# All projections of an attention and mixture-of-experts block as one plain float32 multiply each, in place of three products of rounded and remainder halves

## The chip, the cores and the metric

One Trainium2 chip, of which the program uses one core. The core has five engines that run their own instruction queues in order and signal each other with semaphores: PE (matrix multiply, with PEld for its weight loads), DVE (vector), ACT (scalar activation), POOL (GpSimd) and SP, which here only starts transfers. The metric is the device time of one execution in microseconds (us), as the median of the runs shown.

## The reference, cut to what matters

```python
x = L0_attn_x                                        # 16 sequences x 256 tokens x 128
h = _layernorm(x) * (1 + ca) + sa                    # modulation from c
x = x + ga * attention(h)
h = _layernorm(x) * (1 + cb) + sb
x = x + gb * experts(h)

# attention (one head of 128)
q = silu(h @ wq); k = sigmoid(h @ wk); v = h @ wv; f = 1 - k
# gated linear scan over the 256 tokens with decay f, read out by q
gate = sigmoid(h @ wg1 @ wg2)
out = layernorm(scan * gate) * norm_w @ wo

# experts: 8 experts, hidden 256, the two best per token
hid_e = relu(h @ W1[e] + b1[e])
out = sum_e score_e * (hid_e @ W2[e] + b2[e])        # score_e is 0 outside the best two
```

The projections that this case is about are `h @ wq`, `h @ wk`, `h @ wv`, `h @ (wg1 @ wg2)`, `h @ W1[e]` and `(score_e * hid_e) @ W2[e]`. The kernel runs every token through all eight experts and weighs their hidden rows with the scores.

## The kernel before, in words

The 4096 tokens are cut into 8 groups of 512. A round works on three groups at once: the front of group g+1 (first normalization, keys, queries, values and gate), the scan and output of group g ("attention"), and the experts of group g-1. There are ten rounds, from -1 to 8. Round -1 has a front only, round 0 front and attention, rounds 1 to 6 all three, round 7 attention and experts, round 8 experts only. Rounds 1 to 6 are a loop of three passes with two rounds in its body (`Fori`, L235), so that after rounds 2 and 4 every engine branches back.

The order of work in a round is written out by hand in `ORDER` (L23), `FIRST_ORDER` (L38) and `LAST_ORDER` (L45). Each engine walks through the same list and issues its own part of each step, in order. The steps of the attention are `diag`, `level` 1 to 7, `cross`, `mix` (the scan, as triangular products that are doubled level by level), `norm2`, `out`, `norm3`, `route`. Between two levels DVE multiplies `qk` by the decay (L667), and PE cannot begin the next level before that. The steps of the experts are, for each expert i: `up` (PE, two halves of 128 hidden rows, L898), `relu` (ACT, L457), `spread` (PE spreads the expert's scores over 128 partitions, L890), `weigh` (DVE multiplies hidden by scores, L709), `round` (ACT makes the rounded copy of the weighted rows, L463), `rest` (POOL for one half, DVE for the other, makes the remainder, L360 and L717), `down` (PE, L908), and at the end `final`, `back` and `add`.

A projection is a `split_product` (L757): both operands exist as a rounded copy `_hi` and a remainder `_lo` in the type `F32R`, and three matmuls are added up in PSUM, hi by hi, hi by lo, lo by hi. The copies of the activations are made in each round: `hT_hi` on ACT (L404) and `hT_lo` on POOL (L349) for the front, `h2_hi` on ACT (L448) and `h2_lo` on DVE (L705) for `up`, `w_hid_hi` on ACT and `w_hid_lo` on POOL and DVE for `down`. Those of the weights are made once: `w_in` (L408, L512), `w1` (L344, L478), `w2` (L358, L482). All other matmuls (levels, `cross`, `mix`, `out`, `route`) are plain float32 already, and the transposes too; `spread` and `bias` are one `F32R` matmul each.

## Time and profile before

| | before |
|---|---|
| time, median of 3 runs (lowest to highest) | 455.11 us (454.3 to 455.4) |
| span of the profiled execution | 450.7 us |
| PE busy, matmuls | 377.6 us (84%), 1961 records |
| PE busy, weight loads (overlapping) | 307.3 us (68%) |
| DVE busy | 357.6 us (79%), 832 |
| ACT busy | 229.2 us (51%), 386 |
| POOL busy | 153.9 us (34%), 152 |
| DMA | 7.40 MB, nearly all in the first two of 40 slices |

The span is that of one execution taken by the profiler; the time of a run is about 4.4 us longer, which lies around the span (start and end of the program). Times inside the trace count from the span's start. Matmul records overlap, because the end of one is modelled and reaches beyond the start of the next; the pace of PE is read from the starts. In a row, `x8` counts instructions, `[4.36 <-DVE qk L667]` is idle time of the engine before the row and what ended it, and PEclk is the share of full speed that PE's clock was granted.

### The profile page before, as it was taken

How to read it: one execution, taken by the hardware profiler on the slowest of the kernel's cores; microseconds unless marked ns; L12 is line 12 of the kernel's file. 1: busy time of each engine (PE TensorE's matmuls, PEld its weight loads, DVE VectorE, ACT ScalarE, POOL GpSimd, SP SyncE). 2: the span in 40 equal slices, each digit the busy share in tenths (PEclk: the TensorE clock that was granted, in tenths of full speed). 3: DMA queues.
4: the chain of work that ended last, by engine and by line, in shares of the span. 5: the costliest groups of instructions: out<-in, count | busy, mean ns of one | idle time of the engine just before them, and what ended most of it. 6: DMA issues, size and time to landing. Idle time of an engine off the chain costs nothing.

```text
span 450.7 us, 6444 instructions
## 1 busy us (share of the span) xinstructions
PE 377.6 (84%) x1961; PEld 307.3 (68%) x1961; DVE 357.6 (79%) x832; ACT 229.2 (51%) x386; POOL 153.9 (34%) x152
## 2 busy tenths in 40 slices
PE   4647779997999885997999886998999889977894
PEld 3536669776777664776777675876787678755672
DVE  3583366989999894889999894988999899797583
ACT  1521234575556553475556453475556556444672
POOL 2450250454035321354035331353125432233252
PEclk9975666999999897999999897998999899989999
DMA  7200000000000001000100001000010000000000
GB/s 212 94 0 1 0 24 2 0 2 0 24 24 2 1 1 49 0 0 0 31 16 0 1 0 49 0 0 0 12 35 0 0 1 23 1 0 1 25 1 23
DMA packets 11451, 7.40 MB, mean 16 GB/s; under 512 B 744, under 2 KB 10784, under 8 KB 11424
## 3 DMA queue, kind: packets, MB, share of 16 engines
q1 hardware_dynamic: 11280, 6.72, 5.0%
q10 hardware_dynamic: 144, 0.39, 0.2%
q8 instruction: 8, 0.13, 0.1%
q14 instruction: 19, 0.16, 0.1%
HBM read 5.01 MB, written 2.10 MB: 16 GB/s over the span
## 4 chain that ended last, share of the span: by engine, by line
PE 39%; DVE 37%; issue 11%; POOL 7%; ACT 4%; DVEq 1%; POOLq 0%; ACTq 0%
PE sum_ps L734 8%; PE pC L734 8%; PE hid_ps L734 6%; DVE x2n L555 5%; PE pA L734 5%; POOL w_hid_lo L362 5%; DVE qk L667 4%; DVE w_hid_lo L719 3%; DVE weighted L714 3%; PE pB L734 3%; PE pD L734 2%; DVE stat L543 2%; PE spread_ps L734 2%; DVE decay L562 2%; POOL rstd L326 2%
## 5 line engine op out<-in xcount | busy, mean ns | idle before, releaser
L362 POOL TENSOR_TENSOR w_hid_lo<-weighted,w_hid_hi 128x512 fp32r<-128x512 f32 x64 | 91.0, 1430 | 148.0 <-ACT w_hid_hi L466 147.8
L461 ACT ACTIVATE hid<-hid_ps,b1T 128x512 f32<-128x512 f32 x128 | 83.1, 682 | 38.0 <-DVE weighted L714 25.4
L466 ACT ACTIVATE w_hid_hi<-weighted 128x1024 fp32r<-128x1024 f32 x64 | 67.1, 1060 | 46.3 <-DVE weighted L714 31.3
L714 DVE TENSOR_TENSOR weighted<-hid,spread_ps 128x1024 f32<-128x1024 f32 x64 | 77.6, 1212 | 11.1 <-PE spread_ps L734 7.4
L719 DVE TENSOR_TENSOR w_hid_lo<-weighted,w_hid_hi 128x512 fp32r<-128x512 f32 x64 | 61.9, 994 | 2.4 <-ACT w_hid_hi L466 2.3
L734 PE MATMUL sum_ps<-w_hid_hi,w_hi 128*128 128x512 f32 x128 | 53.8, 421 | 5.7 <-DVE w_hid_lo L719 2.9
L734 PE MATMUL hid_ps<-h_hi,w_hi 128*128 128x512 f32 x128 | 56.2, 439 | 0.9 <-ACT hid L461 0.8
L734 PE MATMUL hid_ps<-h_hi,w_lo 128*128 128x512 f32 x128 | 51.8, 405 | 0.0
L734 PE MATMUL hid_ps<-h_lo,w_hi 128*128 128x512 f32 x128 | 51.7, 404 | 0.0
L734 PE MATMUL sum_ps<-w_hid_hi,w_lo 128*128 128x512 f32 x128 | 51.1, 399 | 0.0
L734 PE MATMUL sum_ps<-w_hid_lo,w_hi 128*128 128x512 f32 x128 | 51.1, 399 | 0.0
L667 DVE TENSOR_TENSOR qk<-qk,decay 128x512 f32<-128x512 f32 x48 | 36.2, 754 | 11.2 <-PE pC L734 6.5
L324 POOL TENSOR_TENSOR var_eps<-mean_var,eps 128x4 f32<-128x4 f32 x24 | 4.8, 199 | 90.3 <-DVE mean_var L549 90.0
L734 PEld LDWEIGHTS sum_ps<-w_hid_hi,w_hi 128*128 128x128 f32 x128 | 24.6, 192 | 15.8 <-POOL w_hid_lo L362 8.1
L734 PE MATMUL spread_ps<-sT,pick 72*128 72x512 f32 x64 | 27.8, 434 | 4.2 <-DVE weighted L714 3.5
L734 PEld LDWEIGHTS hid_ps<-h_hi,w_hi 128*128 128x128 f32 x128 | 25.1, 196 | 5.8 <-ACT hid L461 2.4
L734 PEld LDWEIGHTS hid_ps<-h_hi,w_lo 128*128 128x128 f32 x128 | 24.9, 194 | 6.1
L734 PEld LDWEIGHTS sum_ps<-w_hid_hi,w_lo 128*128 128x128 f32 x128 | 24.3, 190 | 5.7
L326 POOL TENSOR_TENSOR rstd<-var_eps,minus_half 128x4 f32<-128x4 f32 x24 | 27.2, 1133 | 1.9
L734 PEld LDWEIGHTS hid_ps<-h_lo,w_hi 128*128 128x128 f32 x128 | 25.1, 196 | 3.8
L734 PEld LDWEIGHTS sum_ps<-w_hid_lo,w_hi 128*128 128x128 f32 x128 | 24.6, 192 | 4.3
L734 PE MATMUL pD<-qk 128*96 128x64 f32 (+1 forms) x128 | 17.3, 284 | 10.4 <-DVE qk L667 10.4
(179 smaller groups left out, 712.3 us busy)
## 6 DMA issues: line engine op xcount, KB each, us to landing
x_sb<-in_L_attn_x_dram SPq DMA_DIRECT2D x8, 256.0 KB, 3.0
out_dram<-res SPq DMA_DIRECT2D x8, 256.0 KB, 2.3
w_sb<-in_L_ffn_W_dram SPq DMA_DIRECT2D x1, 1024.0 KB, 6.8
wmod_sb<-in_L_wmod_dram ACTq DMA_DIRECT2D x1, 384.0 KB, 3.3
wg_sb<-in_L_attn_wg_dram SPq DMA_DIRECT2D x2, 64.0 KB, 3.4
w_in<-in_L_attn_wq_dram SPq DMA_DIRECT2D x1, 64.0 KB, 2.6
w_in<-in_L_attn_wk_dram SPq DMA_DIRECT2D x1, 64.0 KB, 2.2
w_in<-in_L_attn_wv_dram SPq DMA_DIRECT2D x1, 64.0 KB, 2.3
```

Of the source, the lines that this page charges most:

```text
L324: pool.tensor_tensor(var_eps[:, i], mean_var[:, i, :, 1], eps4[:], ALU.add).then_inc(eps_added[i], 1)
L326: pool.tensor_tensor(rstd[:, i], var_eps[:, i], minus_half[:], ALU.pow).then_inc(rstd_ready[i], 1)
L362: pool.tensor_tensor(w_hid_lo[:, i % 2, 0], weighted[:, i % 2, 0], w_hid_hi[:, i % 2, 0].bitcast(F32), ALU.subtract).then_inc(rest_ready[0 ...
L461: act.activation(hid[:, i % 2, j], hid_ps[j][:], ACT.Relu, bias=b1T[:, i * HH + j:i * HH + j + 1]).then_inc(hid_ready[j], 1)
L466: act.activation(w_hid_hi[:, i % 2], weighted[:, i % 2], ACT.Copy).then_inc(rounded, 1)
L543: last = dve.bn_stats(stat[:, i, t], src[:, t])
L555: last = dve.tensor_scalar(out_tile[:, t], src[:, t], mean_var[:, i, t, 0:1], rstd[:, i, t:t + 1], ALU.subtract, ALU.mult)
L562: return dve.tensor_tensor(decay[m + 1][:], pair[:, :, 0], pair[:, :, 1], ALU.mult)
L667: dve.tensor_tensor(part_view, part_view, over.unsqueeze(3).to_broadcast([D, 2, blocks, m]), ALU.mult).then_inc(carried[i + 1], 1)
L714: dve.tensor_tensor(weighted[:, i % 2], hid[:, i % 2], spread_ps[:].unsqueeze(1).to_broadcast([P, HH, GROUP]), ALU.mult).then_inc(weighted ...
L719: dve.tensor_tensor(w_hid_lo[:, i % 2, 1], weighted[:, i % 2, 1], w_hid_hi[:, i % 2, 1].bitcast(F32), ALU.subtract).then_inc(rest_ready[1], 1)
L734: return pe.matmul(o, lhsT, rhs, start=start, stop=stop)
```

## The change

All `_hi` and `_lo` tensors of activations and weights go, with the instructions that fill them and the steps `round`, `rest` and `h2_lo`. Each projection becomes one matmul call on the plain float32 tensors. `weighted` gets three buffers (`DEEP`) where it had two, and `weigh` waits for the `down` of three experts before. The three orders are written anew: `down` moves forward to where `weighted` is ready. `spread`, `bias` and the attention's steps stay as they are.

```diff
 ORDER = [
     ("diag", 0), ("wog", 0), ("up", 0), ("level", 1), ("relu", 0), ("turn", 0), ("up", 1), ("relu", 1),
-    ("spread", 0), ("weigh", 0), ("round", 0), ("level", 2), ("up", 2), ("relu", 2), ("spread", 1),
...
+    ("spread", 0), ("weigh", 0), ("level", 2), ("up", 2), ("relu", 2), ("spread", 1), ("weigh", 1),
+    ("bias", 0), ("level", 3), ("up", 3), ("down", 0), ("spread", 2), ("level", 4), ("relu", 3), ("weigh", 2),
+    ("up", 4), ("down", 1), ("relu", 4), ("stats1", 0), ("spread", 3), ("level", 5), ("weigh", 3),
+    ("level", 6), ("up", 5), ("down", 2), ("level", 7), ("spread", 4), ("relu", 5), ("cross", 0), ("norm1", 0),
+    ("weigh", 4), ("mix", 0), ("spread", 5), ("weigh", 5), ("up", 6), ("down", 3), ("relu", 6), ("up", 7),
+    ("down", 4), ("spread", 6), ("norm2", 0), ("relu", 7), ("keys", 0), ("weigh", 6), ("down", 5), ("out", 0),
+    ("queries", 0), ("spread", 7), ("weigh", 7), ("down", 6), ("vgate", 0), ("vgate", 1), ("norm3", 0),
+    ("decays", 0), ("down", 7), ("final", 0), ("route", 0), ("back", 0), ("add", 0),
 ]
...
         @block.gpsimd
-                    elif step == "norm1":
-                        pool.wait_ge(hT_hi_ready, ahead)
-                        wait(pool, vg_ps[1], now)
-                        pool.tensor_tensor(hT_lo[:], hT[:], hT_hi[:].bitcast(F32), ALU.subtract).then_inc(hT_lo_ready, 1)
...
-                        pool.tensor_tensor(w2_lo[:], w2_sb[:], w2_hi[:].bitcast(F32),
-                                           ALU.subtract).then_inc(setup_pool, 1)
-                    elif step == "rest":
-                        pool.wait_ge(rounded, expert_count(i, before))
-                        pool.tensor_tensor(w_hid_lo[:, i % 2, 0], weighted[:, i % 2, 0], w_hid_hi[:, i % 2, 0].bitcast(F32),
-                                           ALU.subtract).then_inc(rest_ready[0], 1)
...
         @block.scalar
-                        act.activation(hT_hi[:], hT[:], ACT.Copy).then_inc(hT_hi_ready, 1)
...
-                        act.activation(h2_hi[:, par], h2T[:, par], ACT.Copy).then_inc(h2_hi_ready, 1)
...
-                    elif step == "round":
-                        act.wait_ge(weighted_ready, expert_count(i, before))
-                        wait_expert(act, down_done, i - 2, before)
-                        act.activation(w_hid_hi[:, i % 2], weighted[:, i % 2], ACT.Copy).then_inc(rounded, 1)
...
         @block.vector
-                    elif step == "h2_lo":
-                        dve.wait_ge(h2_hi_ready, now)
-                        wait_expert(dve, up_ps[HH - 1], E - 1, older)
-                        dve.tensor_tensor(h2_lo[:, par], h2T[:, par], h2_hi[:, par].bitcast(F32),
-                                          ALU.subtract).then_inc(h2_lo_ready, 1)
...
-                        for half in rest_ready:
-                            wait_expert(dve, half, i - 2, before)
-                        dve.tensor_tensor(weighted[:, i % 2], hid[:, i % 2],
+                        wait_expert(dve, down_done, i - DEEP, before)
+                        dve.tensor_tensor(weighted[:, i % DEEP], hid[:, i % 2],
...
         @block.tensor
                     elif step == "keys":
-                        pe.wait_ge(hT_lo_ready, ahead)
+                        pe.wait_ge(hT_ready, ahead)
                         if first:
-                            pe.wait_ge(setup_dve, DVE_SETUP["w_in_lo"])
+                            pe.wait_ge(qkv_loaded, 48)
                         wait(pe, og_ready, now)
-                        split_product(pC[:], w_in_hi[:, 1], w_in_lo[:, 1], hT_hi[:], hT_lo[:]).then_inc(k_ps, 1)
+                        mm(pC[:], w_in[:, 1], hT[:]).then_inc(k_ps, 1)
...
-                            last = split_product((pD, pA)[i][:, t * 2 * D:(t + 1) * 2 * D], hT_hi[:, tok], hT_lo[:, tok],
-                                                 w_hi, w_lo)
+                            last = mm((pD, pA)[i][:, t * 2 * D:(t + 1) * 2 * D], hT[:, tok],
+                                      w_in[:, 2:4].rearrange("k j d -> k (j d)"))
...
                     elif step == "up":
                         if i == 0:
-                            pe.wait_ge(h2_lo_ready, before)
+                            pe.wait_ge(h2T_ready, before)
...
-                            split_product(hid_ps[j][:], w1_hi[:, i, w], w1_lo[:, i, w], x_hi, x_lo).then_inc(up_ps[j], 1)
+                            mm(hid_ps[j][:], w1_sb[:, i, w], h2T[:, 1 - par]).then_inc(up_ps[j], 1)
...
-                        for half in rest_ready:
-                            pe.wait_ge(half, expert_count(i, before))
+                        pe.wait_ge(weighted_ready, expert_count(i, before))
                         for j in range(HH):
-                            mm(sum_ps[:], w2_hi[:, i, j], w_hid_hi[:, i % 2, j], start=False, stop=False)
-                            mm(sum_ps[:], w2_hi[:, i, j], w_hid_lo[:, i % 2, j], start=False, stop=False)
-                            last = mm(sum_ps[:], w2_lo[:, i, j], w_hid_hi[:, i % 2, j], start=False,
+                            last = mm(sum_ps[:], w2_sb[:, i, j], weighted[:, i % DEEP, j], start=False,
```

## Rows read from the trace of the kernel before

**Rows 1.** The page, busy time, share and instructions of each engine.

```profile
PE 377.6 (84%) x1961; PEld 307.3 (68%) x1961; DVE 357.6 (79%) x832; ACT 229.2 (51%) x386; POOL 153.9 (34%) x152
```

**Rows 2.** The page, the chain that ended last, shares by engine.

```profile
PE 39%; DVE 37%; issue 11%; POOL 7%; ACT 4%; DVEq 1%; POOLq 0%; ACTq 0%
```

**Rows 3.** Windows of rounds 1, 3, 5 to 8: us, PE, PEld, DVE, ACT, POOL, PEclk.

```profile
67.36:116.44 49.08, 45.02 (x236) 37.06 (x236) 43.06 (x102) 27.35 (x48) 17.19 (x16) 0.92 0.00 1
...
164.02:217.71 53.69, 44.50 (x240) 36.07 (x239) 43.65 (x102) 27.64 (x48) 17.21 (x16) 0.94 0.03 10
...
265.21:320.04 54.83, 46.67 (x241) 37.92 (x240) 43.77 (x102) 27.90 (x48) 17.09 (x16) 0.91 0.03 10
320.04:367.60 47.56, 43.47 (x241) 35.56 (x240) 43.65 (x102) 27.60 (x48) 17.41 (x16) 0.96 0.04 11
367.60:413.25 45.65, 40.00 (x219) 32.52 (x217) 38.18 (x84) 23.23 (x38) 13.87 (x12) 0.96 0.02 6
413.25:450.70 37.45, 29.57 (x126) 20.91 (x124) 22.71 (x37) 20.45 (x32) 11.81 (x8) 1.00 0.05 15
```

**Rows 4.** Waits of PE in round 6: us in total, times, longest.

```profile
PE pD L765 <- DVE on L555: 1.9, 1, 1.9
...
PE spread_ps L922 <- ACT sumT L473: 0.2, 1, 0.2
```

**Rows 5.** Waits of PE in round 5, its longest.

```profile
PE pD L734 <- DVE qk L667: 4.4, 1, 4.4
```

**Rows 6.** Timeline of PE: start, us, instructions, at full clock.

```profile
284.28 0.40 PE L734 MATMUL hid_ps<-h_hi,w_hi 128*128 128x512 f32 x1
...
284.97 0.40 PE L734 MATMUL spread_ps<-sT,pick 72*128 72x512 f32 x1
285.21 1.00 PE L734 MATMUL pB<-qk 128*128 128x64 f32 x8
```

**Rows 7.** Timeline of PE, values and gate of one round, first and last.

```profile
313.74 0.28 PE L734 MATMUL pD<-w_in_hi,hT_hi 128*128 128x256 f32 x1
...
315.03 0.28 PE L734 MATMUL pA<-w_in_hi,hT_lo 128*128 128x256 f32 x1
```

**Rows 8.** Tile spread_ps, 9.5 to 10 us: ns min/median/max, first and last start.

```profile
L734 PEld LDWEIGHTS spread_ps<-wmod_sb,cT x2: 101/108/114, 9.6 to 9.6; 128*16 128x16 f32 x2
L734 PE MATMUL spread_ps<-wmod_sb,cT x2: 396/409/422, 9.6 to 9.8; 128*16 128x128 f32 x2
```

**Rows 9.** Timeline of PE in round -1.

```profile
15.55 0.77 PE L734 MATMUL pC<-hT_hi,w_in_hi 128*128 128x512 f32 x1 [3.75 <-DVE w_in_lo L512]
16.12 0.63 PE L734 MATMUL pC<-hT_lo,w_in_hi 128*128 128x512 f32 x1
...
18.47 0.41 PE L734 MATMUL pD<-w_in_lo,hT_hi 128*128 128x256 f32 x1
```

**Rows 10.** Groups of DVE in round 6: busy us, mean ns, then idle before.

```profile
L719 DVE TENSOR_TENSOR w_hid_lo<-weighted,w_hid_hi 128x512 fp32r<-128x512 f32 x8 | 7.4, 955 | 0.4 <-ACT w_hid_hi L466 0.4
L667 DVE TENSOR_TENSOR qk<-qk,decay 128x512 f32<-128x512 f32 x6 | 4.7, 775 | 0.4 <-PE pC L734 0.2
L555 DVE TENSOR_SCALAR x2n<-x,mean_var,rstd 128x128 f32<-128x128 f32 x4 | 3.5, 936 | 0.0
L555 DVE TENSOR_SCALAR on<-og,mean_var,rstd 128x128 f32<-128x128 f32 x4 | 3.0, 820 | 0.3 <-POOL rstd L326 0.3
...
L555 DVE TENSOR_SCALAR xn<-x_sb,mean_var,rstd 128x128 f32<-128x128 f32 x4 | 1.1, 333 | 0.0
```

**Rows 11.** Timeline of POOL in round 6, beside x2n on DVE.

```profile
361.29 3.04 POOL L362 TENSOR_TENSOR w_hid_lo<-weighted,w_hid_hi 128x512 fp32r<-128x512 f32 x2 [0.78 <-ACT w_hid_hi L466]
```

**Rows 12.** Timeline of DVE in round 0, beside the remainder of w1 on POOL.

```profile
23.82 4.60 DVE L562 TENSOR_TENSOR decay<-decay 128x128 f32<-128x128 f32 x1
```

**Rows 13.** Windows of round 0.

```profile
20.64:47.00 26.36, 16.60 (x87) 14.86 (x85) 15.79 (x36) 7.39 (x12) 7.38 (x4) 0.63 0.00 1
47.00:67.36 20.36, 14.61 (x67) 12.63 (x67) 11.08 (x33) 6.41 (x13) 8.74 (x8) 0.67 0.04 13
```

## What the change does to the time, predicted from these rows

> **What bounds the kernel now.** I read the page's busy shares first, then the chain that ended last, then the windows round by round, then the waits and the timelines of PE and DVE inside one round. The page says that PE and DVE are both nearly full, ACT half and POOL a third [rows 1], and the chain is shared by PE and DVE almost evenly [rows 2]. The windows make that sharper: a round whose neighbour lies in the same loop pass takes 47.56 us, and DVE works 43.65 of them [rows 3]. PE's figure there overlaps itself, so I count its waits: six in that round, 1.9 down to 0.2 us, 3.9 in all [rows 4], and a granted clock of 0.96 of full, which is 1.9 us of lost work. PE is doing something for 42 of 47.6 us at full speed. So neither engine can be relieved alone: what DVE is spared shortens the round only as far as PE has waits, and what PE is given more goes almost wholly on top. Rounds 3 and 5, which begin with the branch back, take 53.69 and 54.83 [rows 3]: there DVE starts late and PE waits 4.4 for it [rows 5], and its clock falls after that.
>
> **The price of one product on PE.** Now: three records whose starts lie (284.97 - 284.28) / 3 = 0.23 apart at full clock, so 0.69 [rows 6]. Values and gate have 256 columns, twelve records in a round, (315.03 - 313.74) / 11 = 0.117 apart, 0.35 for three [rows 7]. Plain float32: a level is four calls in the code and eight records in the trace [rows 6], so one call makes two records. How fast they take 512 columns no row shows, since all plain matmuls here move 128 columns or fewer and most load 128 columns of weights, which can set their pace. One place separates the two: in the setup 128 columns move over 16 columns of weights, and the weight load takes 0.11 [rows 8]. Its two records start 0.2 apart and last up to 422 ns. In the same phase 512 and 256 rounded columns last 0.63 and 0.41, that is 0.86 ns for a column (the 1.2 GHz level) and 0.19 fixed [rows 9]. 422 less 190 over 128 is 1.8 ns: a plain record takes two cycles for a column. At 2.4 GHz that is 512 x 2 / 2.4 = 0.43 a record, 0.86 a product, and 0.43 for 256 columns. Bounds: below, one cycle, two records at 0.23, 0.46; above, the rounded record's surplus over its 512 / 2.4 = 0.213, 8%, on the plain one too: 0.93. I take 0.86, since the only record that shows the moving side says two cycles.
>
> The Trainium skill, FP8 and Floating Point Precision, section TensorE Precision Notes, says that true FP32 is four passes through the array (H*H, H*L, L*H, L*L), which speaks against this change, as the kernel now makes three. Four passes at the trace's 0.23 would be 0.92 a product, an estimate, and the time would come out near 490; no row here shows a 512-column plain product.
>
> **A round on PE.** 16 `up`, 16 `down`, keys and queries are 34 products: 34 x (0.86 - 0.69) = +5.8; four of values and gate: 4 x (0.43 - 0.35) = +0.3. Together +6.1 a round (bounds -8.3 and +8.6). Nothing covers it, since PE has work queued nearly everywhere.
>
> **What the round gets back.** DVE loses its half of `rest`, 7.4 [rows 10], `h2_lo`, 0.7, and a slowing: `on` and `x2n` are the same four instructions as `xn`, which takes 1.1, yet they take 3.0 and 3.5 [rows 10] while POOL makes remainders beside them [rows 11]. So DVE falls from 43.65 to about 31. ACT loses `round` and two copies, POOL nearly all. These savings count only through PE's waits. The wait for `on`, 1.9, goes: its chain is 1.9 shorter, and `up` 6, `down` 3, `up` 7, `down` 4 now stand in front of `norm2`, eight products, 6.9 us of work. The waits for `weighted` (0.6) and for the remainder (0.3) go. What remains or is new: `down` 1 no longer stands between levels 5 and 6, so PE waits there for the DVE multiply, 0.78 [rows 10], about 0.8; `cross` and the turn of `xn` 0.8; `norm3` 0.7, since between `out` and it stand only queries, one `spread`, `down` 6 and the gate, 4.6 us, against some 5.3 of statistics, POOL and `x2n`; `back` 0.2. That is 2.5 for 3.9: -1.4. With the 1.9 wait gone I expect the half-clock stretch behind it to go as well: -1.9. The moved `down` and the third buffer add no wait: `weigh` i waits for `down` i-3, which the order puts ahead of it. The DMAs are the same.
>
> **The sum, against the profiled span of 450.7 us.** Round 6, and 2 and 4, which are within 0.1 of it: 6.1 - 1.4 - 1.9 = +2.8 each, +8.4. Round 3 begins with the branch back: the late DVE stays, and so does the clock behind it; the longer `up` 0 and 1 cover 0.7 of the wait: 6.1 - 1.4 - 0.7 = +4.0. Round 5 lost 4.9 to the clock against 3.2 in round 3 [rows 3], and that further stretch, 1.7, goes: +2.3. Round 1 starts at half clock (0.92, 3.9 lost) and keeps that: 6.1 - 1.4 = +4.7. Round 7 has no front: 32 x 0.17 - 1.4 = +4.0. The last round is 37.45, of which PE's records are 96 x 0.23 for products and some 3.9 for the rest, 26; of the 11.4 between them some 6.8 stay (the scores at the start; final, back and add at the end), and 4.6 were waits for `round` and `rest`: 5.4 - 4.6, say +1.0. Before round 1: keys wait 3.75 for `w_in_lo` [rows 9], of which about 2.5 goes, as `hT` must still be made; products there cost at half clock 2 x 0.85 - 3 x 0.43 = 0.4 more, with values and gate +1.7 in round -1 and +1.3 on round 0's path; the `decay` instruction that stood 4.60 beside the remainder of `w1` [rows 12] falls to about 0.3, and `x2n` beside that of `w2` by about 2.0. -2.5 + 1.7 + 1.3 - 4.3 - 2.0 = -5.8. In all 8.4 + 4.0 + 2.3 + 4.7 + 4.0 + 1.0 - 5.8 = +18.6: a span of 469, and since the median of 455.1 lies 4.4 above this span, a time of 473 or 474. I say 473.
>
> **The rivals.**
> *The waits stay.* If the chains of the attention and not DVE's load make PE wait, or the product costs 0.93, little is given back: 6.1 x 6 + 5.4 x 2 - 5.8 = +42, 497, or with the dear product and the relief 455 + 18.6 + 2.5 x 7 = 491. For it: most waits name a chain. Against it: the two longest chain members shrink from 3 us to 1.1.
> *The clock is freed: faster.* After my sum 28.6 us are still lost to half clock: 3.9 in round 1, 3.2 each in rounds 3 and 5, 1.8 in round 7, and 0.37 x 26.36 + 0.33 x 20.36 = 16.5 in round 0 [rows 3, 13]. If a PE with more queued work, and a round 0 without its 5 us stall, held full clock, all of it would come back: 445. It turns the sign when more than 18.6 of the 28.6 come back. For it: the clock of round 0 fell behind the stall that goes. Against it: the 4.4 wait at the branch stays, and the levels of round 0 leave PE idle half the time whatever the products cost.
> The Trainium skill, TensorE: Matmul & The Clock Gate, section What's actually happening, says that the default state is throttled and activity releases the throttle; by that rule the trace agrees, as the low clocks here follow waits of PE, and a denser PE would end nearer 445.
> *One cycle for a column.* At 0.46 a product PE falls to 33.5 and DVE to 31 in a round, and with some 5 of waits a round takes 38 or 39: 455 - 9 x 7 - 6, about 386. Against it: the 422 ns of [rows 8]; for it only that the end of a record is modelled.
>
> **How the numbers follow.** The sum as it stands 0.70, with its own range of 462 to 484 (a third of the waits and of the clock either way); the waits stay or the product is dear 0.14, 484 to 497; the clock 0.10, 443 to 456; one cycle 0.05; other 0.01. 0.3% is 1.4 us, about what the runs of this kernel (454.3 to 455.4) can tell from no change. Faster: the one cycle and most of the clock's case, 0.13; same 0.03; slower 0.84. The range of 450 to 488 leaves out the one cycle, half of the clock's case and the upper part of the first rival, 0.18.
>
> **What would show it.** After the change a product of `up` should be two records 0.43 apart; DVE should be busy about 31 us in a round and `on` and `x2n` take 1.1; the wait of PE for `on` should be gone and one between levels 5 and 6 be there; a round inside a loop pass should take about 50 us, one behind the branch 57 or 58. I am wrong if the two records lie 0.23 apart, if the clock stays full behind the branch, or if PE waits more than 4 us in round 6.

## The result and the profile after

The changed kernel takes 441.56 us, median of four runs (440.6 to 442.24), against 454.71 us (454.12 to 455.4) for the kernel before, timed beside it: a ratio of 0.972, 95% interval 0.969 to 0.976. It is faster by 2.8%. Forecast were 473 us, 450 to 488. The 4.4 us by which the prediction went from a span of 469 to a time of 473 are not all outside the span: the profiled execution of the changed kernel took 441.0 us for a span of 439.3, 1.7 more, and executions of the kernel before with a span of 450.7 took 452.4 to 452.5. The rest is that the profile before is of one of its shorter executions. So the medians fall by 13.2 us and the spans, by which the stretches are compared below, by 11.4.

First the page of the changed kernel, its busy shares and the shares of the chain that ended last:

```profile
PE 398.0 (91%) x1657; PEld 243.1 (55%) x1657; DVE 259.2 (59%) x759; ACT 155.4 (35%) x303; POOL 40.5 (9%) x78
...
PE 79%; DVE 14%; issue 3%; ACT 2%; POOL 1%; DVEq 0%; POOLq 0%; ACTq 0%
```

Against [rows 1, 2] the kernel has one bound in place of two: PE's share of the chain went from 39 to 79%, DVE's from 37 to 14%, and "issue", time in which an engine waited for nothing that the profile shows, from 11 to 3%.

The windows of the same stretches as in [rows 3, 13]: round 0, then rounds 1, 3 and 5 to 8 (us, PE, PEld, DVE, ACT, POOL, PEclk):

```profile
18.45:59.90 41.45, 31.34 (x145) 25.26 (x144) 20.84 (x69) 9.61 (x22) 5.44 (x8) 0.63 0.03 7
59.90:108.01 48.11, 46.28 (x198) 27.99 (x199) 31.95 (x94) 18.50 (x37) 4.31 (x7) 1.00 0.00 1
...
156.62:205.63 49.01, 46.89 (x203) 28.35 (x202) 31.76 (x92) 18.90 (x37) 4.31 (x7) 1.00 0.04 11
...
254.24:303.21 48.97, 46.88 (x202) 28.35 (x201) 31.75 (x92) 18.89 (x37) 4.32 (x7) 1.00 0.04 11
303.21:351.84 48.63, 46.63 (x203) 28.32 (x202) 31.76 (x92) 18.89 (x37) 4.31 (x7) 1.00 0.04 11
351.84:399.13 47.29, 42.76 (x187) 25.65 (x185) 26.90 (x74) 14.98 (x28) 2.41 (x4) 1.00 0.02 6
399.13:439.30 40.17, 33.24 (x94) 15.47 (x92) 14.05 (x28) 12.91 (x23) 0.00 (x0) 0.97 0.04 13
```

All six rounds of the loop are now nearly alike, at full clock, with PE busy for 46.6 of 48.6 us. An ordinary round is longer than before (48.63 for 47.56); what became shorter are the two rounds behind the branch back, 3 and 5, the time before round 1 and, by 1.0, round 1. PE's waits in round 6, against the six of [rows 4]:

```profile
PE pD L677 <- DVE qk L620: 0.8, 1, 0.8
PE pB L702 <- DVE x2n L508: 0.5, 1, 0.5
PE pA L702 <- DVE xn L508: 0.3, 1, 0.3
PE spread_ps L857 <- ACT sumT L432: 0.2, 1, 0.2
PE pB L677 <- DVE qk L630: 0.2, 1, 0.2
```

Together 2.0 for 3.9; the wait for `on` is gone and the one between levels 5 and 6 is there. Now DVE's timeline at the branch back, first the kernel before (L724 is `add`, the last instruction of round 2's steps; L654 is `diag`, the first of round 3's), then the changed kernel (`add` L667, `diag` L607):

```profile
168.41 0.68 DVE L724 TENSOR_TENSOR res<-spread_ps,x 128x512 f32<-128x512 f32 x1
174.49 0.69 DVE L654 TENSOR_TENSOR at<-pB,ident 128x512 f32<-128x512 f32 x1 [5.39 <-issue]
```

```profile
160.93 0.68 DVE L667 TENSOR_TENSOR res<-spread_ps,x 128x512 f32<-128x512 f32 x1
161.54 0.69 DVE L607 TENSOR_TENSOR at<-pB,ident 128x512 f32<-128x512 f32 x1
162.36 0.69 DVE L620 TENSOR_TENSOR qk<-qk,decay 128x512 f32<-128x512 f32 x1
```

The 5.39 us in front of `diag` have no releaser, and they are gone. The DMA view of the 16 us from the start of round 3 shows what else happens there, in the kernel before:

```profile
q1 hardware_dynamic: 1056, 0.52, 11.2%
q14 instruction: 3, 0.02, 0.4%
```

q1 and q14 are DMA queues, each with its packets, MB and share. Besides the load of `x` and the store of the output, which go on in every round (the first two of the 40 slices move some 3.4 of the 7.40 MB), there are three packets of kind instruction. The same view of the changed kernel has none; its page counts 7 on q14 in the whole execution, where the page before counts 19, 0.16 MB, so about 8 KB each.

| stretch (us) | before | forecast | after | before, loop written out | after, loop written out |
|---|---|---|---|---|---|
| ahead of round 1 | 67.4 | -5.8 | 59.9 (-7.5) | 67.7 | 59.8 |
| round 1 | 49.1 | +4.7 | 48.1 (-1.0) | 48.8 | 48.0 |
| rounds 2, 4, 6, each | 47.5 to 47.6 | +2.8 | 48.6 (+1.0) | 47.1, 46.1, 47.4 | 48.5 |
| round 3 | 53.7 | +4.0 | 49.0 (-4.7) | 47.4 | 48.5 |
| round 5 | 54.8 | +2.3 | 49.0 (-5.9) | 46.2 | 48.5 |
| round 7 | 45.7 | +4.0 | 47.3 (+1.6) | 44.2 | 48.9 |
| round 8 | 37.5 | +1.0 | 40.2 (+2.7) | 37.5 | 40.2 |
| span | 450.7 | 469.3 | 439.3 | 432.4 | 439.4 |

The last two columns are the third and fourth experiment.

### The profile page after: what moved, and what is told of

Same layout as the page of the kernel before. It is cut to its first block, busy times and chain, and to the rows that moved or that the text cites. A ratio compares the mean times of both kernels' runs of the same rounds, so it can differ in the third digit from the quotient of the medians.

```text
span 439.3 us, 5370 instructions
## 1 busy us (share of the span) xinstructions
PE 398.0 (91%) x1657; PEld 243.1 (55%) x1657; DVE 259.2 (59%) x759; ACT 155.4 (35%) x303; POOL 40.5 (9%) x78
## 4 chain that ended last, share of the span: by engine, by line
PE 79%; DVE 14%; issue 3%; ACT 2%; POOL 1%; DVEq 0%; POOLq 0%; ACTq 0%
PE hid_ps L677 25%; PE sum_ps L677 23%; PE pC L677 9%; PE pA L677 5%; PE pB L677 4%; PE spread_ps L677 4%; PE pD L677 3%; DVE x2n L508 2%; DVE qk L620 2%; DVE weighted L661 2%; DVE stat L496 2%; DVE xn L508 2%; PE pA L702 1%; PE pB L702 1%; DVE x L649 1%
## 5 line engine op out<-in xcount | busy, mean ns | idle before, releaser
L677 PE MATMUL hid_ps<-h2T,w_sb 128*128 128x512 f32 x256 | 122.2, 599 | 0.2 <-ACT hid L424 0.2
L677 PE MATMUL sum_ps<-weighted,w_sb 128*128 128x512 f32 x256 | 120.0, 592 | 0.0
L424 ACT ACTIVATE hid<-hid_ps,b1T 128x512 f32<-128x512 f32 x128 | 85.0, 685 | 85.7 <-PE hid_ps L677 48.1
L677 PEld LDWEIGHTS sum_ps<-weighted,w_sb 128*128 128x128 f32 x256 | 48.0, 190 | 55.6 <-issue 54.8
L677 PEld LDWEIGHTS hid_ps<-h2T,w_sb 128*128 128x128 f32 x256 | 45.1, 190 | 36.9 <-issue 33.7
L677 PE MATMUL spread_ps<-sT,pick 72*128 72x512 f32 x64 | 45.8, 716 | 2.1 <-DVE weighted L661 1.4
L677 PEld LDWEIGHTS pC<-qk 128*128 128x128 f32 x128 | 17.5, 200 | 7.4 <-issue 5.0
L677 PEld LDWEIGHTS pD<-qk 128*96 128x96 f32 (+1 forms) x128 | 15.0, 185 | 10.3 <-DVE qk L620 8.6
L677 PE MATMUL pC<-qk 128*128 128x64 f32 x128 | 17.1, 278 | 1.7 <-DVE qk L600 1.0
L677 PE MATMUL pB<-qk 128*128 128x64 f32 (+1 forms) x96 | 15.2, 299 | 2.5 <-DVE qk L630 1.7
L677 PE MATMUL pA<-qk 128*64 128x64 f32 (+1 forms) x128 | 14.9, 264 | 1.6 <-DVE qk L620 1.6
```

Of the source, the lines that this page charges most:

```text
L424: act.activation(hid[:, i % 2, j], hid_ps[j][:], ACT.Relu, bias=b1T[:, i * HH + j:i * HH + j + 1]).then_inc(hid_ready[j], 1)
L677: return pe.matmul(o, lhsT, rhs, start=start, stop=stop)
```

## Experiments

The question is why DVE is no longer late behind the branch. **Theory 1**: DVE's part of a loop pass must be loaded anew at the branch when it is too long. Counted in the trace from branch to branch, with its waits and register instructions, a pass of DVE has 285 instructions in the kernel before and 251 in the changed one. **Theory 2**: DVE has less to do, and the gap is covered or no longer arises. The Trainium skill, Runtime: NRT & Kernel Launch, section Instruction fetch mechanics, says that a taken branch whose target is not among the instructions still held forces a fetch by DMA before the engine goes on. The three packets of kind instruction around the gap agree.

**1. A longer body, in the changed kernel.**

```diff
                     elif step == "weigh":
 ...
                                           ALU.mult).then_inc(weighted_ready, 1)
+                        if not isinstance(g, int):
+                            for n in range(3):
+                                dve.memset(extra[:, par, i, n:n + 1], 0.0)
```

> The changed kernel with 48 tiny VectorE instructions (a memset of one column, about 60 ns) added to each pass of the loop, three behind each weigh, so that VectorE's part of a pass is 299 instructions where the changed kernel has 251 and the kernel before 285. Theory 1 (the late VectorE at the branch back is the loading of its own instructions, which a body as long as that of before does not keep): the gap of about 5 us in front of the first copy to the attention tile comes back in rounds 3 and 5, TensorE's clock falls to half behind it, both rounds grow from 49 to 53 to 55, and the time from 441.6 to 450 to 454. Theory 2 (the gap went because VectorE has less to do and the chain in front of the branch is shorter): VectorE has 17 us to spare in a round, the additions are 1.4 us of them, no gap, 441 to 443.

445.46 us (0.984, 0.980 to 0.987), under the expected 450 to 454. The gap is back:

```profile
163.68 0.69 DVE L607 TENSOR_TENSOR at<-pB,ident 128x512 f32<-128x512 f32 x1 [2.60 <-issue]
...
166.05 0.29 DVE L515 TENSOR_TENSOR decay<-decay 128x128 f32<-128x128 f32 x1 [0.86 <-issue]
```

The first is `diag` of round 3, the second a `decay` behind it, and three packets of kind instruction are back too. Rounds 3 and 5 take 50.80 and 50.65, their neighbours 48.6 as ever. Theory 1 has the place and the cause; the size is smaller than expected, since PE waits only 1.2 us here and keeps full clock.

**2. The same instructions ahead of the loop.**

```diff
+            for n in range(48):
+                dve.memset(extra[:, n:n + 1], 0.0)
             dve.wait_ge(setup_act, ACT_SETUP["cond_sigmoid"])
```

> The same 48 memsets, but at the start of VectorE's program, where it waits 5.3 us for the first load; its loop pass keeps 251 instructions, and all that follows stands 48 instructions further on. Theory 1: no gap at the branch, 441 to 442.5. If the place of the body in the program decided and not its length, the gap would come here too: 450 to 454. Theory 2: 441 to 442.5.

444.14 us (0.979, 0.976 to 0.982), over the expected 442.5. No gap: rounds 3 and 5 take 49.09 and 48.98. What the time is longer by lies elsewhere, 1.6 us ahead of round 1 and 1.4 in round 7. It is the length of the body, not its place.

**3 and 4. Both kernels with the loop written out.**

```diff
-            with eng.Fori(0, NG // 2 - 1) as j:
+            for j in range(NG // 2 - 1):
```

> The kernel before with its loop written out: the six rounds stand one behind another, no branch back, the same instructions else. Theory 1: rounds 3 and 5 fall from 53.7 and 54.8 to the 47.6 of rounds 2, 4 and 6, 13.3 us in all, and TensorE keeps full clock there: 455 - 13.3 = 442 (440 to 444), equal to the changed kernel. Theory 2: VectorE is as loaded as before and stays late there: 452 to 456.

> The changed kernel with its loop written out. Rounds 3 and 5 are only 0.4 us longer than their neighbours in the changed kernel, so by both theories at most 1 us is to be had: 440 to 442. If the branch still costs it something that the windows hide, it falls to 436 or lower.

The kernel before falls to 436.65 us (0.963, 0.961 to 0.966; 434.1 to 436.9, and the profile is of the lowest), under the expected 440 to 444. The changed one falls to 440.46 (0.971, 0.968 to 0.974; the profile is of its highest, 441.2). Windows of rounds 3 to 6 of the kernel before without the branch:

```profile
163.60:211.00 47.40, 43.52 (x241) 35.59 (x240) 43.39 (x102) 27.46 (x48) 18.00 (x16) 0.96 0.04 12
211.00:257.08 46.08, 41.88 (x241) 34.18 (x240) 43.46 (x102) 27.35 (x48) 17.27 (x16) 1.00 0.04 12
257.08:303.29 46.21, 41.99 (x240) 34.16 (x239) 43.39 (x102) 27.33 (x48) 17.25 (x16) 1.00 0.04 12
303.29:350.68 47.39, 43.49 (x240) 35.50 (x239) 43.41 (x102) 27.45 (x48) 18.01 (x16) 0.96 0.04 12
```

DVE is as loaded as ever, 43.4 us, and rounds 3 and 5 are ordinary rounds: the gap needs the branch. With the first run, where it came back beside a DVE that was busy for 31.8 us of a round, theory 2 is out. More came back than expected, and rounds 4, 5 and 7 are at full clock in this execution, where the kernel before had 0.96, 0.91 and 0.96. And without the branch the changed kernel is the slower of the two, by 3.8 us of the medians. The products did get dearer; the branch paid for it.

**5. Up alone back in three rounded products, loop written out.**

```diff
-                            mm(hid_ps[j][:], w1_sb[:, i, w], h2T[:, 1 - par]).then_inc(up_ps[j], 1)
+                            mm(hid_ps[j][:], w1_hi[:, i, w], x_hi, stop=False)
+                            mm(hid_ps[j][:], w1_hi[:, i, w], x_lo, start=False, stop=False)
+                            mm(hid_ps[j][:], w1_lo[:, i, w], x_hi, start=False).then_inc(up_ps[j], 1)
```

with `h2_hi`, `h2_lo`, `w1_hi` and `w1_lo` made as in the kernel before.

> The change on one side only, with the loop written out: keys, queries, values, gate and down are plain as in the changed kernel, up is again three rounded products, with its rounded and remainder copies of h2T in each round (one copy on ScalarE, one subtraction on VectorE) and of w1 in the setup. If the plain product costs 0.17 us more than three rounded ones on TensorE and nothing hides it, as predicted, 16 products give back 2.7 us in each round with experts: 48.5 becomes 45.8 to 46.5, the last round falls from 40.2 by 2 to 2.7, the time before round 1 grows by up to 4.3 (the remainder of w1 beside VectorE), and the time is 440.5 - 8 x 2.4 + 4 = 425 (421 to 429). Rival: TensorE waits for the chain of h2T, its rounded copy and its remainder at the head of each round, and half or more of the 2.7 is lost: 432 to 440.

425.35 us (0.936, 0.932 to 0.940), where 425 was expected. The window of round 4:

```profile
202.55:248.41 45.86, 43.99 (x219) 31.25 (x218) 32.14 (x93) 19.29 (x39) 4.31 (x7) 1.00 0.04 12
```

16 products less dear by 2.65 us together is 0.17 each, as forecast, and DVE pays 0.4 for it. Ahead of round 1 the kernel is 5.2 us longer than the fourth (65.05 for 59.83), where up to 4.3 was expected.

**6. The remainder of w1 in eight pieces.**

```diff
-                        pool.tensor_tensor(w1_lo[:], w1_sb[:], w1_hi[:].bitcast(F32),
-                                           ALU.subtract).then_inc(setup_pool, 1)
+                        for e in range(E):
+                            last = pool.tensor_tensor(w1_lo[:, e], w1_sb[:, e], w1_hi[:, e].bitcast(F32), ALU.subtract)
+                        last.then_inc(setup_pool, 1)
```

> As the kernel with up alone split, but GpSimd makes the remainder of w1 in eight subtractions of 256 columns where it made one of 2,048. If the 4.6 us that one VectorE instruction of round 0 took in the kernel before is VectorE held for the whole of GpSimd's one instruction, the eight let it in between: the instruction takes 1 us or less, and before round 1 up to 3.5 us are won. Rival: the two engines share in any case, VectorE loses the same time in smaller parts: within 1 us of the kernel with one subtraction.

422.17 us (0.929, 0.924 to 0.934), the fastest of all: ahead of round 1 61.13 us, 3.9 less. First POOL's and DVE's timelines with one subtraction (the fifth run), then with eight:

```profile
21.00 4.50 POOL L336 TENSOR_TENSOR w_lo<-w_sb,w_hi 128x2048 fp32r<-128x2048 f32 x1 [7.36 <-ACT w_hi L447]
```

```profile
21.45 4.59 DVE L632 TENSOR_TENSOR qk<-qk,decay 128x512 f32<-128x512 f32 x1 [0.60 <-PE pC L694]
```

```profile
21.60 6.46 POOL L337 TENSOR_TENSOR w_lo<-w_sb,w_hi 128x256 fp32r<-128x256 f32 x8 [7.96 <-ACT w_hi L448]
```

```profile
21.68 1.18 DVE L633 TENSOR_TENSOR qk<-qk,decay 128x512 f32<-128x512 f32 x1 [0.59 <-PE pC L695]
22.79 0.81 DVE L528 TENSOR_TENSOR decay<-decay 128x128 f32<-128x128 f32 x1
```

One DVE instruction that met the long subtraction was held until its end; with pieces it gets in between, and POOL takes 2 us longer, off the path.

**7. POOL's work put back beside DVE, in the changed kernel.**

```diff
+                    elif step == "weigh":
+                        if i == 0:
+                            pool.wait_ge(w2_loaded, 16)
+                        pool.wait_ge(weighted_ready, expert_count(i, before))
+                        pool.tensor_tensor(scrap[:, par, i], w2_row, w2_row, ALU.subtract)
```

(`w2_row` stands for the 256 columns of expert i in `w2_sb`, read twice over as 512.)

> The changed kernel with one GpSimd subtraction of 128x512 added behind each weigh (into a tile that nobody reads), which is the place and the size of GpSimd's half of the removed remainder; nothing waits for it. If VectorE's on and x2n took 3.0 and 3.5 us in the kernel before because GpSimd worked beside them, they go from 1.1 and 1.3 to 2 to 3.5 here, TensorE's wait for x2n grows from 0.5 to 2 to 2.7, and each round with experts and norm3 grows by 1.5 to 2: 450 to 456 in all. Rival: it was ScalarE's copies or the load of VectorE itself: x2n stays near 1.3 and the time within 2 us of 441.6.

448.79 us (0.987, 0.980 to 0.993; 446.6 to 451.0, and the profile is of one of 450.9), 7 more than the changed kernel and a little under the expected 450. The two groups on DVE from 108 to 205 us (rounds 2 and 3), changed kernel first:

```profile
L508 DVE TENSOR_SCALAR x2n<-x,mean_var,rstd 128x128 f32<-128x128 f32 x8 | 2.6, 381 | 0.0
...
L508 DVE TENSOR_SCALAR on<-og,mean_var,rstd 128x128 f32<-128x128 f32 x8 | 2.2, 342 | 0.6 <-POOL rstd L315 0.6
```

```profile
L514 DVE TENSOR_SCALAR x2n<-x,mean_var,rstd 128x128 f32<-128x128 f32 x7 | 4.3, 667 | 0.0
L514 DVE TENSOR_SCALAR on<-og,mean_var,rstd 128x128 f32<-128x128 f32 x8 | 3.6, 515 | 0.6 <-POOL rstd L316 0.6
```

By their busy time, as in [rows 10], four instructions go from 1.3 to 2.5 and from 1.1 to 1.8 us (one record of `x2n` is missing), PE waits 1.5 for `x2n` where it waited 0.5, and a round is 0.96 longer. POOL beside DVE is a cause, but here it brings back only part of the 3.5 and 3.0 of [rows 10]; what made the rest is not shown.

**8 and 12. How long may the body be?** As the first, with 8 and with 16 memsets in a pass.

> The changed kernel with 8 tiny VectorE instructions added to each pass, 259 where 251 show no gap at the branch and 299 do. If the limit is 256 instructions of a pass, a gap of 2 to 5 us stands in front of the first copy to the attention tile in rounds 3 and 5 and the packets of kind instruction come back around it; if the limit lies between 259 and 285, no gap and no packets there. Time 441 to 446 either way.

> The changed kernel with 16 tiny VectorE instructions added to each pass, 267, between 259 (no gap) and 285 (the kernel before, a gap of 5). One look for the length at which the packets of kind instruction come back around the branch; 440 to 446 either way.

One time each: 440.24 and 449.6 us. With 259 instructions `diag` follows `add` without a gap, rounds 3 and 5 take 49.07 and 48.97, and the branch has no packet on q14. With 267:

```profile
161.18 0.69 DVE L670 TENSOR_TENSOR res<-spread_ps,x 128x512 f32<-128x512 f32 x1
164.74 0.69 DVE L607 TENSOR_TENSOR at<-pB,ident 128x512 f32<-128x512 f32 x1 [2.88 <-issue]
```

```profile
q14 instruction: 4, 0.03, 0.7%
```

and rounds 3 and 5 take 51.11 and 52.43. That is 5.5 of the 9.4 us between the two times; most of the rest lies in rounds 7 and 8 and ahead of round 1, and with one time each no more is made of it. The edge lies between 259 and 267 instructions. The Trainium skill, Runtime: NRT & Kernel Launch, section Instruction fetch mechanics, gives blocks of 16 KiB, 256 instructions, of which two are held. The runs show an edge near one such block, and not at it, and packets of about 8 KB on q14.

**9. The remainders in pieces, in the kernel before.** Loop written out, `w1_lo` and `w2_lo` in eight subtractions each, as in the sixth.

> The kernel before with its loop written out, and GpSimd's remainders of w1 and w2 each made in eight subtractions of 256 columns in place of one of 2,048. If round 1 began at half clock because the one long subtraction of w2 held VectorE's x2n (3.07 us for four instructions) and made TensorE wait 3.3 us just after its clock had risen, then x2n takes 2 us or less here, the wait is 2 us or less, and round 1 falls from 48.8 at a clock of 0.92 to 46 to 47.4; with the 3.5 us of round 0, 436.7 becomes 429 to 433. Rival: round 1 starts at half clock whatever stands ahead (what the prediction assumed): round 1 stays at 48.5 or above, and the time is 433 to 435.

433.42 us (0.955, 0.953 to 0.958). Round 0 gives 3.5 us, but round 1 does not move, 48.91. In pieces POOL still works beside `x2n`, and PE still waits 3.3 us for it. The expectation for round 1 failed, because the wait did not go, and the rival of this expectation (round 1 starts at half clock whatever stands ahead) is not excluded by this run.

**10. A shorter body, in the kernel before.** The loop is kept. In it the statistics of three of the four 128-token tiles are left out, and these tiles are normalized with older ones.

```diff
+                tiles = NT if isinstance(now, int) else 1
-                for t in range(NT):
+                for t in range(tiles):
                     last = dve.bn_stats(stat[:, i, t], src[:, t])
 ...
-                for t in range(NT):
+                for t in range(tiles):
                     last = dve.bn_aggr(mean_var[:, i, t], stat[:, i, t])
```

> The kernel before with its loop kept, in which VectorE takes the statistics of one of the four 128-token tiles and leaves out those of the other three in the loop (36 instructions less in a pass, 249 where it had 285); the other tiles are normalised with older figures. Theory 1 (length of VectorE's body): no gap at the branch, no packets of kind instruction around it, rounds 3 and 5 within 1 us of rounds 2, 4 and 6, and the time 434 to 441, of which up to 1.5 us a round is the work left out. Theory 2 (VectorE is late because it is loaded): the gap stays, about 4 to 5 us, and 445 to 452.

429.74 us (0.950, 0.946 to 0.954), under the expected 434 to 441. No gap, and no packet on q14 at the branch:

```profile
166.67 0.69 DVE L725 TENSOR_TENSOR res<-spread_ps,x 128x512 f32<-128x512 f32 x1
167.41 0.69 DVE L655 TENSOR_TENSOR at<-pB,ident 128x512 f32<-128x512 f32 x1
```

Rounds 3 and 5 take 45.76 and 45.58, rounds 4 and 6 45.30 and 45.24, with DVE still at 41 us. The left-out statistics are worth about 0.8 us a round against the third run's 46.1 at full clock; the rest is the gap and the clock, which was full in rounds 3 to 6.

**11. A late DVE without any loading.**

```diff
+                        if not isinstance(g, int) and par == 1:
+                            dve.wait_ge(w1_loaded, 16)
+                            for n in range(4):
+                                dve.tensor_tensor(extra[:, n], w1_sb[:, 0:4], w1_sb[:, 0:4], ALU.subtract)
                         dve.wait_ge(level_ps[0], now)
```

> The changed kernel with four VectorE subtractions of 128x1024 (1.2 us each, into a tile that nobody reads) ahead of the first copy to the attention tile in rounds 1, 3 and 5: VectorE is late by 4.8 us there as it was behind the branch in the kernel before, without any loading of instructions. The prediction's step was that a TensorE wait of 4.4 us at this place takes the clock down behind it. If so: a wait of 3.5 to 4.5 us, half clock for about 6 to 7 us, rounds 1, 3 and 5 longer by 5.5 to 7 and 458 to 463 in all. If the clock fell for another reason: full clock, rounds longer by 3.5 to 4.5, 452 to 455.

458.11 us (1.010, 1.008 to 1.013). PE in round 3, then the windows of its clock:

```profile
170.34 0.79 PE L681 MATMUL spread_ps<-sT,pick 72*128 72x512 f32 x1
174.03 1.47 PE L681 MATMUL pD<-qk 128*128 128x64 f32 x8 [2.91 <-DVE qk L624]
175.31 3.29 PE L681 MATMUL hid_ps<-h2T,w_sb 128*128 128x512 f32 x4
```

```profile
172.00:174.00 2.00, 0.00 (x0) 0.00 (x0) 1.87 (x4) 0.00 (x0) 0.00 (x0) 1.00 0.00 0
174.00:176.00 2.00, 1.97 (x9) 1.71 (x10) 2.00 (x4) 0.00 (x0) 0.00 (x0) 0.65 0.00 0
176.00:178.00 2.00, 2.00 (x4) 0.71 (x3) 1.24 (x3) 0.64 (x1) 0.00 (x0) 0.50 0.00 0
178.00:180.00 2.00, 2.00 (x13) 1.66 (x12) 0.97 (x1) 0.73 (x2) 0.00 (x0) 0.99 0.00 0
```

The wait is 2.9 us, less than expected: `diag` starts 5.14 us after `add`, where in the kernel before it was 6.08, and the dearer `up` covers 0.7 more. The clock falls behind the wait and is back at 178. Round 3 takes 53.96, 4.95 above its 49.01: 2.9 of wait, and 1.7 of clock by the rows above (0.65, 0.50 and 0.99 of 2.00 us each). So the prediction's link between a wait at the branch and the clock behind it holds in this run.

**13 and 14. The clock at the start of round 1.** In the changed kernel a GpSimd subtraction of the size of that of `w2`, behind the third deviation of round 0; in the kernel before, loop written out, the remainder of `w2` moved from there to among the levels.

```diff
+                    elif step == "norm3" and isinstance(g, int) and g == 0:
+                        pool.wait_ge(w2_loaded, 16)
+                        pool.tensor_tensor(scrap[:], w2_sb[:], w2_sb[:], ALU.subtract)
```

```diff
-                    elif step == "norm3" and isinstance(g, int) and g == 0:
+                    elif step == "level" and i == 1 and isinstance(g, int) and g == 0:
                         pool.wait_ge(setup_act, ACT_SETUP["w2_hi"])
```

> The changed kernel with one GpSimd subtraction of 128x2048 (into a tile that nobody reads) behind the third deviation of round 0, where the kernel before made the remainder of w2. Theory: round 1 of the kernel before ran at half clock at its start because x2n was held there and TensorE waited 3.3 us for it just after its clock had risen; the changed kernel waits 0.7 and stays at full clock. If so, x2n takes about 3 us here, the wait is 2.3 to 3.3, TensorE's clock falls behind it, round 1 (48.1 at a clock of 1.00) takes 50 to 53, and with 2 us before it the time is 445 to 449. Rival: the clock of round 1 follows the denser round 0 and not this wait: round 1 stays within 1 us of 48.1, 442 to 444.5.

> The kernel before with its loop written out and GpSimd's remainder of w2 made right behind that of w1, among the levels of round 0, in place of behind the third deviation. Theory as in the run beside it: x2n of round 0 takes about 1.1 to 1.5 us in place of 3.07, TensorE's wait for it falls from 3.3 to about 1.5, the clock stays full and round 1 falls from 48.8 (0.92) to 46 to 47.4; before round 1 the subtraction costs what it saves behind, within 2 us, so 433 to 437 in all. Rival: round 1 still starts at half clock and takes 48.5 or more.

442.58 us (0.978, 0.974 to 0.983) and 436.88 (0.964, 0.962 to 0.967). The first decides nothing: the subtraction ended at 57.0, just as `x2n` began, PE waited 1.2 us, and round 1 stayed at 48.09. The second shows it. In the kernel before PE waits for `x2n` ahead of round 1 as in the first row, and its clock is at half until about 75; here it waits as in the second, and the window behind is at full clock:

```profile
65.09 1.11 PE L765 MATMUL pB<-ident,x2n 128*128 128x128 f32 x4 [3.32 <-DVE x2n L555]
```

```profile
PE pB L765 <- DVE x2n L555: 1.4, 1, 1.4
```

```profile
68.00:72.00 4.00, 3.55 (x26) 3.11 (x25) 3.40 (x14) 2.12 (x8) 0.00 (x0) 1.00 0.01 4
```

Round 1 falls from 48.80 to 47.31. The move costs 1.0 us ahead of it, and rounds 5 and 7 had a half-clock stretch in this execution (47.57 and 45.61 us) that they did not have in the profiled execution of the third run; the medians, 436.88 and 436.65, show no gain.

## Why the prediction was wrong

**The step that failed: rounds 3 and 5, "the late DVE stays, and so does the clock behind it".** Forecast +4.0 and +2.3, measured -4.7 and -5.9: 17 of the 30 us between the forecast span and the measured one. The prediction took the gap in front of `diag` for a property of the branch. It is one of the length of DVE's pass, and the removed `rest` and `h2_lo` with their waits took 34 instructions out of it, from above the edge to below it. Body longer (1, 12), body shorter (10), place shifted (2) and branch gone (3) all agree. A clock that stays full behind the branch was among the prediction's own signs of being wrong, and it did stay full, 1.00 in rounds 3 and 5. The rows that could have told were in the trace before: "issue" as the releaser, and the packets of kind instruction beside it. Its second half was right where a wait of that kind was made again: the clock followed (11). It does not follow every wait of nearly that length: PE waits 2.7 us for `x2n` in round 7 of the changed kernel, and the clock of that round is 1.00.

**Round 1, "starts at half clock and keeps that": +4.7, measured -1.0.** The prediction priced the shorter `x2n` of round 0 at 2.0 us and overlooked that PE's wait for it, 3.3, is what round 1's clock hung on; in the changed kernel the wait is 0.7. Run 14 shows the link in the kernel before; run 13 did not bring the wait back, so in the changed kernel it is inferred.

**Rounds 2, 4 and 6: +2.8, measured +1.0.** Forecast were +6.1 of products, -1.4 of waits and -1.9 of clock. The mis-sized term is what the waits give back. First the price of the products: the stretch from level 1 (`pC`) to level 2 (`pD`), with two products and a `spread`, in round 4 of the third run and then in round 3 of the changed kernel, both at full clock:

```profile
214.87 1.00 PE L734 MATMUL pC<-qk 128*128 128x64 f32 x8
...
216.06 0.47 PE L734 MATMUL hid_ps<-h_hi,w_hi 128*128 128x512 f32 x1
...
217.77 1.00 PE L734 MATMUL pD<-qk 128*128 128x64 f32 x8
```

```profile
159.52 1.88 PE L677 MATMUL hid_ps<-h2T,w_sb 128*128 128x512 f32 x4
161.24 1.00 PE L677 MATMUL pC<-qk 128*128 128x64 f32 x8
...
162.51 1.88 PE L677 MATMUL hid_ps<-h2T,w_sb 128*128 128x512 f32 x4
...
164.47 1.00 PE L677 MATMUL pD<-qk 128*128 128x64 f32 x8
```

It took 217.77 - 214.87 = 2.90 and takes 164.47 - 161.24 = 3.23, so a product costs 0.165 more, the forecast 0.17, and run 5 gives 0.17 for each of its 16. (Counted from the first record of `up` the two stretches are 1.71 and 1.96, which would be 0.125 each; but the transposes ahead of it take 0.35 before and 0.43 after, so part of the price stands there.) Then 34 products, with values and gate at 0.08, are +5.9. Yet round 4 of the third run and any of the fourth, both at full clock, are 46.08 and 48.50, only 2.4 apart. So the round got back 3.5 us, where 1.4 were forecast. PE's idle time shows 2.3 of them, 4.2 against 1.9. It leaves out a part of each wait, since it counts from the modelled end of the record before: ahead of the third run's wait for `x2n` a record starts at 253.81 and the next at 254.91, 1.10 for a pace of 0.23, so 0.87 is lost where the row says 0.70. Where the rest lies was not taken apart. The clock was over-priced as well: rounds at 0.96 are 0.9 to 1.3 longer than those at 1.00 in the third run, not 1.9. And its cause there stays open: the 1.9 wait for `on` stands in all of that run's rounds, before full clock in some and half in others.

**What was right.** A plain product as two records, 0.43 apart and 0.86 in all: four records take 159.52 to 161.24, 1.72, so 0.43 each. Waits that remain in round 6: 2.5, measured 2.0. DVE at 31, measured 31.75, with `on` and `x2n` at 1.1 and 1.3; POOL beside them as the reason (7), though in the seventh run for just under half of the size. Keys from 15.55 to 13.07, the forecast 2.5. The `decay` of 4.60 at 0.28. Round 7, +1.6 for +4.0, round 8, +2.7 for +1.0, and ahead of round 1, -7.5 for -5.8, are off in size: together -3.2 for a forecast -0.8.

**The rivals.** The rival that came closest is the freed clock, 443 to 456 at 0.10: from round 1 on the clock did stay full. But 16.5 of the 28.6 us that it had to give lay in round 0, which stayed at 0.63 over its 41.45 us although the 4.60 stall went; and it took the 4.4 wait at the branch as given, as the forecast did, and that wait was the larger part. That its 445 lies near the measured time is luck. Without the branch the forecast's sign holds, 436.65 to 440.46, at a fifth of its size.

## What to carry to other kernels

Before a gap at a branch is taken as fixed, look at what ends it: where the answer is "issue" and packets of kind instruction stand beside it, count the instructions of each engine in a pass, waits too, and see on which side of the edge the change leaves them. "Issue" alone does not tell: in round 3 of the changed kernel DVE stands 2.9 us "<- issue" in front of a `weighted`, with no instruction packet near. A change that makes the bounding engine's work dearer can still win by that, and then the gain belongs to the loop and not to the change: write the loop out in both kernels and compare again. Here the best of both was to take the plain product where the split one costs VectorE, ScalarE and GpSimd work for every element (`down`) and keep the split one where its parts are made once a round (`up`): 422.17 us, with the loop written out, against 436.65 for the kernel before so written.

## What the runs showed of the hardware

- A loop pass of 249, 251 or 259 VectorE instructions was not loaded again at the branch, one of 267, 285 or 299 was: gaps of 2.60 to 5.39 us ahead of the first instruction, three or four packets on q14. 259 and 267 were executed once each. TensorE's pass is far longer (877 records in the changed kernel, weight loads and waits counted) and showed no such gap at the branch. Why 285 instructions cost 5.4 us and 299 only 2.6 and 0.9 was not tried.
- TensorE's clock was at half (1.2 GHz) behind waits of 4.5, 3.3 and 2.9 us, and at full (2.4 GHz) behind 1.2 and 1.4; behind the 1.9 us wait for `on` it was at either, and behind the 2.7 us wait for `x2n` in round 7 at full in the changed kernel (1.00 over the round) and not throughout with the loop written out (0.97).
- A 512-column plain float32 product takes 0.86 us at full clock, three rounded ones 0.69 in a row; put in the same place among other work, the plain one cost 0.165 more.
- One VectorE instruction that met a GpSimd subtraction of 2,048 columns took 4.6 us in place of 0.3 to 0.7; beside eight of 256 columns two took 0.8 and 1.2. Not every one was held: `qraw`, which reads one operand from PSUM, took its 0.69 at 61.35 beside the subtraction of `w2` (59.21 to 63.76) in the kernel before.
